# Cross-attention over 32 batches: the two heads of a pair joined by two accumulated output products over row-masked weights, and the value bias folded into the output bias once

## The diff under test

The join disappears from ScalarE and VectorE. GpSimd makes, once in each layer, two copies of the output weights in which the rows of the odd (even) heads are zero, and `project` multiplies each half of `o_nrm` by its own copy, both products accumulating in one PSUM range. The value bias is multiplied by the output weights once in each layer (a one-column product, ScalarE adding the output bias), and `take_out` adds that sum.

```diff
-        oTa = sb("oTa", [C, T])
-        oT = sb("oT", [C, T])
+        woh = sb("woh", [C, 2, C])
+        obias = sb("obias", [C, 1])
...
# GpSimd, before the loop over batches
             split_keys(0, 0)
+            pool.wait_ge(w_dma, W_ALL)
+            for h in range(2):
+                if h:
+                    pool.wait_ge(woh_ready, 1)
+                else:
+                    pool.wait_ge(k2_ready, SB)
+                pool.tensor_tensor(woh[:, h, :], wo[:, :], res["headsel"][:, h:h + 1].to_broadcast([C, C]), ALU.mult).then_inc(woh_ready, 1)
...
# TensorE
             def project(b):
-                pe.wait_ge(oT_ready, b + 1)
-                pe.matmul(m1_ps[:, 0:T], wo[:, :], oT[:, :], start=True, stop=True).then_inc(out_done, 1)
+                if b == 0:
+                    pe.wait_ge(woh_ready, 2)
+                pe.wait_ge(onrm_ready, b + 1)
+                for h in range(2):
+                    mm = pe.matmul(m1_ps[:, 0:T], woh[:, h, :], o_nrm[:, h * T:(h + 1) * T], start=(h == 0), stop=(h == 1))
+                mm.then_inc(out_done, 1)
...
# TensorE, before the loop over batches
+            pe.matmul(m1_ps[:, 511:512], wo[:, :], bias[:, 3:4], start=True, stop=True).then_inc(vb_done, 1)
+            pe.wait_ge(obias_ready, 1)
             place_queries(0)
...
# ScalarE
-            def take_first_heads(b):
-                act.wait_ge(onrm_ready, b + 1)
-                act.activation(oTa[:, :], o_nrm[:, 0:T], ACT.Identity, bias=bias[:, 3:4], scale=res["headsel"][:, 0:1]).then_inc(oTa_ready, 1)
-
             def take_out(b):
                 act.wait_ge(out_done, b + 1)
-                act.activation(UPD[:, bass.ds(b * T, T)], m1_ps[:, 0:T], ACT.Identity, bias=bias[:, 2:3]).then_inc(out_taken, 1)
+                act.activation(UPD[:, bass.ds(b * T, T)], m1_ps[:, 0:T], ACT.Identity, bias=obias[:, 0:1]).then_inc(out_taken, 1)
...
-                    if t == 6 and not first:
-                        take_first_heads(b - 1)
...
# ScalarE, before the loop over batches
+            act.wait_ge(vb_done, 1)
+            act.activation(obias[:, :], m1_ps[:, 511:512], ACT.Identity, bias=bias[:, 2:3]).then_inc(obias_ready, 1)
             act.wait_ge(set_up, SETUPS)
             take_queries(0, 0)
...
# VectorE
-            def join_heads(b):
-                dve.wait_ge(oTa_ready, b + 1)
-                dve.scalar_tensor_tensor(oT[:, :], o_nrm[:, T:ROWS], res["headsel"][:, 1:2], oTa[:, :], ALU.mult, ALU.add).then_inc(oT_ready, 1)
-
...
-                        if k == 0 and t == 7 and not first:
-                            join_heads(b - 1)
```

More of the change, by code:

```diff
@@ L346, in xattn_phase @@
         onrm_ready = sem("onrm_ready")
-        oTa_ready = sem("oTa_ready")
-        oT_ready = sem("oT_ready")
+        woh_ready = sem("woh_ready")
+        vb_done = sem("vb_done")
+        obias_ready = sem("obias_ready")
         out_done = sem("out_done")
@@ L827, in _ @@
             take_pv(b, 1)
-            take_first_heads(b)
             take_out(b)
@@ L928, in _ @@
             normalise(B - 1)
-            join_heads(B - 1)
 def rms_phase(nc, res, src, dst, w, ph, nxt):
```

## What the kernel has to compute

```python
def _L1_xattn_ref(q, k, v, Wq, bq, Wk, bk, Wv, bv, Wo, bo):
    qh = (q @ Wq.T + bq).reshape(B, Nq, H, D).transpose(0, 2, 1, 3)
    kh = (k @ Wk.T + bk).reshape(B, Nkv, H, D).transpose(0, 2, 1, 3)
    vh = (v @ Wv.T + bv).reshape(B, Nkv, H, D).transpose(0, 2, 1, 3)
    attn = softmax(einsum('bhqd,bhkd->bhqk', qh, kh) * D ** -0.5, axis=-1)
    out = einsum('bhqk,bhkd->bhqd', attn, vh).transpose(0, 2, 1, 3).reshape(B, Nq, C)
    return out @ Wo.T + bo

x = x + tanh(g_xattn[0]) * _L0_xattn_ref(layernorm(x), ctx, ctx, mask, ...)   # masked twin of the above
x = x + tanh(g_ffn[0]) * _L0_ffn_ref(layernorm(x), ...)
x = x + tanh(g_xattn[1]) * _L1_xattn_ref(layernorm(x), ctx, ctx, ...)
x = x + tanh(g_ffn[1]) * _L1_ffn_ref(layernorm(x), ...)
```

## The kernel as it stood

| | |
|---|---|
| time, median of 3 runs | 2238.89 us (2230.48 to 2241.2) |
| the profiled execution's own time | 2238.41 us |
| its span | 2236.2 us |
| busy over the span: PE, DVE, ACT, POOL | 93%, 70%, 59%, 37% |
| masked cross-attention, 80 to 1100 us: PE, DVE, ACT busy, granted clock | 1001.69, 722.58, 618.37 us of 1020, 0.99 |
| second cross-attention, 1400 to 2040 us: the same | 612.68, 495.34, 458.15 us of 640, 1.00 |

### Profiler output for the unedited kernel

How to read it: one execution, slowest core, us unless ns; L and a number is a source line. 1 busy time by engine, 2 the same in 40 slices (tenths; PEclk the granted TensorE clock), 3 DMA queues, 4 the chain that set the end, 5 groups by cost and what they waited for, 6 DMA issues and landing times. The chain is left out here.

```text
span 2236.2 us, 76552 instructions
## 1 busy us (share of the span) xinstructions
PE 2083.7 (93%) x30372; PEld 1493.8 (67%) x30374; DVE 1563.1 (70%) x4571; ACT 1327.1 (59%) x2326; POOL 834.0 (37%) x709
## 2 busy tenths in 40 slices
PE   4999999999999999979979689999999999999699
PEld 2677777777777777758865257766776776677455
DVE  3677777777777777747744577777777777777467
ACT  2566666666666666632333257767776777677354
POOL 5555555555555555305532223222222322221100
PEclk7999999999999999989988899999999999999799
DMA  5666555555655556310000364554455445544200
GB/s 150 160 151 150 148 147 144 145 146 148 148 145 147 148 147 145 82 35 1 0 19 0 91 147 112 139 139 113 114 141 136 112 119 142 120 122 99 77 8 12
DMA packets 88403, 248.76 MB, mean 111 GB/s; under 512 B 17680, under 2 KB 20152, under 8 KB 87888
## 3 DMA queue, kind: packets, MB, share of 16 engines
q1 hardware_dynamic: 79504, 198.66, 37.0%
q10 hardware_dynamic: 8640, 46.08, 7.0%
HBM read 90.48 MB, written 0.92 MB: 41 GB/s over the span
## 5 line engine op out<-in xcount | busy, mean ns | idle before, releaser
L843 DVE CUSTOM_DVE_ANT_0 p_scratch<-p_row_ps,p_maskb 128x500 f32<-128x500 f32 x768 | 503.3, 674 | 221.6 <-issue 214.3
L845 DVE TENSOR_REDUCE p_mxp<-p_row_ps 128x1 f32<-128x500 f32 x768 | 497.1, 674 | 168.6 <-PE p_row_ps L565 166.2
L588 PEld LDWEIGHTS p_sT_ps<-p_qpack,p_kpack 128*128 128x128 bf16 (+1 forms) x6144 | 439.9, 100 | 219.2 <-issue 62.5
L565 PE MATMUL p_row_ps<-p_kpack,p_qpack 128*128 128x500 bf16 x1536 | 527.2, 381 | 37.6 <-DVE p_mxp L845 14.1
L588 PE MATMUL p_sT_ps<-p_qpack,p_kpack 128*128 128x112 bf16 (+1 forms) x6144 | 547.5, 213 | 6.4 <-ACT p_qpack L761 1.6
L729 ACT ACTIVATE p_pT<-p_sT_ps 128x896 f32<-128x896 f32 x512 | 468.9, 916 | 59.6 <-PE p_sT_ps L588 51.7
L471 POOL TENSOR_TENSOR p_kpart<-p_krest,p_zero 128x500 bf16<-128x500 f32 x192 | 197.0, 1026 | 609.6 <-DVE p_krest L868 609.6
L604 PE MATMUL p_pv_ps<-p_pT,p_vx 128*32 128x112 f32 (+1 forms) x12288 | 405.9, 263 | 6.1 <-issue 5.0
L604 PEld LDWEIGHTS p_pv_ps<-p_pT,p_vx 128*32 128x32 f32 (+1 forms) x12288 | 286.1, 109 | 42.4 <-issue 6.2
L584 PE MATMUL p_sT_ps<-p_pen,identb 128*128 128x448 bf16 (+2 forms) x1024 | 284.3, 306 | 3.0 <-ACT p_qpack L761 1.2
L731 ACT ACTIVATE p_pT<-p_sT_ps 128x448 f32<-128x448 f32 x512 | 278.2, 543 | 0.0
(11 more groups left out here) (245 smaller groups left out, 2362.5 us busy)
## 6 DMA issues: line engine op xcount, KB each, us to landing
p_kpack<-p_kpart SPq DMA_DIRECT2D x768, 187.5 KB, 6.4
x_ctxT<-in_ctxT ACTq DMA_DIRECT2D x60, 750.0 KB, 8.0
p_maskb<-in_mask SPq DMA_DIRECT2D x64, 328.1 KB
p_maskT<-in_maskT SPq DMA_DIRECT2D x32, 336.0 KB, 6.8
e_w<-in_w SPq DMA_DIRECT2D x2, 2048.0 KB
x_ctxT<-in_ctxT SPq DMA_DIRECT2D x2, 1500.0 KB
p_kpack<-p_ones SPq DMA_DIRECT2D x8, 375.0 KB
p_qstack<-p_kpack SPq DMA_DIRECT2D x24, 112.0 KB, 2.3
```

The costliest lines, as they stand in the source:

```text
L565: pe.matmul(row_ps[:, (SB * t + k) % 2, 0:SW], qpack[:, s, t, :, :].rearrange("x h q -> x (h q)"), kpack[:, s, t, k * SW:(k + 1) * SW], st ...
L588: mm = pe.matmul(sT_ps[0:m, k, c:c + ROWS].rearrange("x (h q) -> x h q", q=T), kpack[:, s, t, j * KC:j * KC + m], qpack[:, s, t, :, 0:T], ...
L843: dve.tensor_tensor_reduce(scratch[:, turn, :], bank, maskb[:, s, k * SW:(k + 1) * SW].bitcast(F32), 1.0, -3.0e38, ALU.add, ALU.max, mxp[: ...
L845: dve.tensor_reduce(mxp[:, t, k:k + 1], bank, AX.X, ALU.max).then_inc(s_taken, 1)
```

## Expected

TensorE's instruction stream was taken to bound both cross-attention layers. Added passes of 14 to 16 us, minus 1.1 us at the layer ends, gave about +13 us: 2252 us, range 2242 to 2258.

## Measured

New time over old: 1.0041, so close to no change.

| | before | after |
|---|---|---|
| time, median of 15 runs | 2238.42 us (2230.48 to 2242.83) | 2245.36 us (2233.46 to 2254.14) |
| ratio, after to before | | 1.0041, 95% interval 1.0026 to 1.0055 |
| the profiled execution's own time, its span | 2238.41, 2236.2 us | 2240.45, 2238.4 us |
| busy PE, DVE, ACT, POOL | 93%, 70%, 59%, 37% | 93%, 69%, 58%, 37% |
| granted clock over the first 80 us | 0.74 | 0.81 |

The change makes the kernel slower, by 9.2 us or 0.4% (5.8 to 12.3 us: the ratio and its ends less one, times 2238.42; the two medians lie 6.9 us apart, inside that interval). The profiled execution of after lies 4.9 us under its median, so the difference of the two spans, 2.2 us, understates it; the cause is read from single batches instead.

The account below looks back on a forecast made before the run.

Parts of the forecast that it names:

- The join was off the path: Cross-attention loop: TensorE waited for the joined tile only twice, 4.1 us together; removing about 0.7 us a batch frees non-pacing engines.
- Two more loads and matmuls cost 0.22 to 0.26 us a batch: Output product on TensorE: four passes instead of two, 0.11 to 0.13 us each; 14 to 16 us over 62 batches.
- The layer ends give about 1.1 us back: At two layer ends, 0.8 us of join falls away each, 1.6 us in all; about 1.1 net of longer products.
- The one-time work is hidden: Bias product and pick-up, about 1 us, precede placing the first queries, which already waits 7.0 us (masked layer) and 2.3.
- The sum: Whole kernel: 14 to 16 us of added passes minus 1.1 us at the layer ends, about +13 us: 2252 us.

## Review

### Why the prediction was right: TensorE paces the loop, and the change put two more matmuls into it

The main cause: the product with the output weights became two, which adds two weight loads and two matmuls with f32 operands for each batch to TensorE, and TensorE sets the length of a batch. The stretch from the row score ahead of the product to the one behind it grew from 0.38 to 0.60 us, and the undisturbed batch from 28.04 to 28.26 us in the masked layer and from 24.29 to 24.51 or 24.52 in the other. The product falls inside the loop 31 times in each of two layers; 62 times 0.22 us is 13.6 us.

**The join was off the path (forecast): held.** Before, TensorE waited for the joined tile only at the two layer ends. With the join gone but only one product issued, the batches measured 28.04 and 24.30 us, as before. ScalarE and VectorE lost about 0.7 us of work a batch, and not 0.02 us of it came back.

**Two more loads and matmuls cost 0.22 to 0.26 us a batch (forecast): 0.22.** With the product simply issued twice in the old kernel, join and all, the batches measured 28.26 and 24.52 us and the time 15.5 us more (9.9 to 21.1). The estimate took the step from one matmul to the next to be set by the 128x128 f32 weight load, not by the 56 columns. Cut to 8 columns, the second product shortened a batch by 0.02 or 0.03 us only, so it isn't the columns. That it is the load is argued and not shown: any other part of an f32 matmul that doesn't grow with its columns would measure the same. A cost common to all matmuls it is not: in the kernel before, eight bf16 products of 112 columns, each with its own 128x128 load, took 0.40 us from their start to that of the next row score (1911.20 to 1911.60 us), 0.05 us each, where an f32 matmul of 8 columns took 0.10. The trace of the changed kernel has 192 ns as the median length of one f32 load of the product, and 98 ns for the bf16 load of the row scores. The Trainium skill ("TensorE: Matmul & The Clock Gate", "Weight-path perf modes — Fast Weight Load (FWL) and DoubleRow") says that the fast weight load isn't used for FP32 weights. The trace agrees in that the f32 load is twice as long, and doesn't show what makes it so.

**The layer ends give about 1.1 us back (forecast): 1.35.** From the start of the normalised tile to the start of the last write it was 1.82 and 1.57 us, and is 1.02 both times (974.05 to 975.07 us and 2094.86 to 2095.88). In the first layer the gain is 0.80 us, 0.25 of which was not foreseen: there TensorE, after its wait of 2.06 us for the join, took 0.68 us for one product at a granted clock of 0.50 (971.34 to 972.02 us), which is the lower level, 1.2 GHz. At the second layer's end the same wait left the clock at 1.00, which is 2.4 GHz, and the product took 0.43. In the changed kernel, after the shorter wait of 1.28 us, two products took 0.65 us at 1.00 at both ends. Without those 0.25 us the gain is 1.10 us, the forecast's figure. The lower clock goes with the join: at the first layer's end both kernels that have it (the old one, and the old one with its product twice) took 0.68 us for a product at 0.50, while the three without it ran there at 1.00.

**The one-time work is hidden (forecast): held.** In the masked layer the placing of the first queries waited 7.0 us before and 7.2 us after, in the other layer 2.3 and 2.1 us. The kernel with one product, which does all of that work, wrote its first batch at 111.19 us, the kernel before at 111.09, both with a granted clock of 0.74 over the first 80 us.

**The sum.** 13.6 less 1.35 is 12.3 us, where the forecast had 13; measured were 9.2 us (5.8 to 12.3). The parts that can be read from the traces come out at the upper end of the interval, and 3 us stay unassigned. Nothing in the traces ties them to the change: executions of one kernel differ by as much. The run times alone would not prove the 13.6 us: the changed kernel lay 9.2 us over the old one, with one product left out 2.0 us (-1.8 to +5.6), which makes the second product worth 7.2 us, uncertain by about 5; the old kernel with its product twice lay 15.5 us over. It is the batches that fix the cost. The spans of the two profiled executions differ by 2.2 us only, and that can be followed: the changed kernel's first batch was written 2.9 us earlier, with a granted clock of 0.81 over the first 80 us; and between the first and the 31st write of the second layer 30 batches took 741.36 us against 741.58, although 30 times 0.22 us came in, because fewer of them were longer than usual. Such longer batches hold idle time of TensorE that no engine ends. In the kernel before, PE's waits over the second layer (1400 to 2040 us) were:

```profile
PE p_row_ps L565 <- DVE p_mxp L845: 10.1, 26, 0.4
PE p_row_ps L565 <- issue: 6.7, 9, 1.1
PE p_pv_ps L604 <- issue: 3.4, 1, 3.4
```

and in the changed one:

```profile
PE p_row_ps L573 <- DVE p_mxp L853: 10.1, 26, 0.4
PE p_pv_ps L612 <- issue: 3.5, 4, 1.1
PE p_row_ps L573 <- issue: 1.1, 2, 0.8
```

The wait for VectorE's maxima is the same, 10.1 us in 26 pieces: taking the join off VectorE didn't shorten it. The "issue" idle, which no engine ends, is 10.1 us in one and 4.6 in the other, and in the kernel with one product, which lacks the join too, it was 13.8; so these executions don't tie it to the change.

The traces show when this idle time comes. Between the first and the 31st write of each layer the five traces have 93 pieces of it. Each of the 53 ahead of another product than a row score ends 2.4 to 3.3 us after a 16 KB transfer began on the DMA queue that carries instructions (queue 8, with 231 packets in the kernel before, about one in 9.7 us). Of the 40 ahead of a row score, 36 stand at the start of every second batch, where the programs of the other engines, which loop over pairs of batches, begin a new pass, while TensorE's program is written out for all 32. So TensorE seems to wait for its own instructions in the first kind and for the other engines' loops in the second; no run tests either. The longest piece, 3.41 us in the kernel before, has a granted clock of 0.66 over the 5 us behind it, which mixes the two levels, and makes that kernel's longest batch of the second layer, 28.81 us.

### What to carry to other kernels

Before moving work between engines, look at which one's starts set the length of a loop pass, and price the change there: 0.7 us a batch taken off two engines with slack were worth nothing inside the loop, and 0.22 us put on the pacing one cost 62 times that. Folding a mask into the weights saves an elementwise step but pays with another weight load and matmul for each extra product, and with f32 operands and outputs as narrow as these 56 columns the price hardly depends on the columns: 0.22 us with 56, 0.20 with 8. Where run times scatter more than the effect (here by 20 us against 9), the distance between recurring writes in the trace resolves 0.01 us a pass, and one execution is enough to read it. It tells what an undisturbed pass costs, and not the time of the whole run: here the one gave 12.3 us and the other 9.2.

### What the runs showed of the hardware

At a granted clock of 1.00, two f32 products of 128x56 in a row cost 0.22 us more than one, and still 0.20 us more when the second has 8 columns: about 0.11 us (0.10 with 8 columns) for each weight load with its matmul, although the records give 0.19 us for one load and 0.21 us or more for one matmul. The lengths in the records overlap, and only the starts add up.
